# Splitting the attention maxima on GpSimd before they are turned, with TensorE's work in a step put in another order

## The chip, the cores and the metric

The kernel runs on 1 core of one Trainium2 chip. Its time is the device time of one launch in microseconds. The kernel before took 195.15 us in the median of 3 runs (194.71 to 197.24). The profiled execution is one further run, with a time of its own, 196.33 us, and a span of 194.6 us in the trace.

## The reference, cut to what matters

One layer of a Flamingo-like block on x of shape (16, 64, 256) (batch, channels, positions), with a context of the same shape. First cross attention with 8 heads of 8 channels each, then a gated feed-forward part whose matrices and activations are rounded to 8-bit floats.

```python
def _L0_xattn_ref(x, c, Wq, bq, Wk, bk, Wv, bv, Wo, bo):
    q = _proj(Wq, bq, x)          # einsum('oc,bct->bot') + bias
    k = _proj(Wk, bk, c)
    v = _proj(Wv, bv, c)
    ...                           # to (b, 8 heads, 256 positions, 8 channels)
    q = _rope(q, d_rope)          # rotates 4 of the 8 channels by cos and sin
    k = _rope(k, d_rope)
    scores = jnp.einsum('bhqd,bhkd->bhqk', q, k) / jnp.sqrt(jnp.float32(kc))
    p_attn = jax.nn.softmax(scores, axis=-1)
    out = jnp.einsum('bhqk,bhkd->bhqd', p_attn, v)
    ...
    return _proj(Wo, bo, out)

def _L0_ffn_ref(x, w_gating, w_linear):   # _qdot: both sides to float8_e4m3, bf16 out
    activations = jax.nn.gelu(_qdot(x, w_gating[0])) * _qdot(x, w_gating[1])
    return _qdot(activations, w_linear)

x = x + jnp.tanh(g_xattn[0]) * _L0_xattn_ref(_layernorm(x), ctx, ...)
x = x + jnp.tanh(g_ffn[0]) * _L0_ffn_ref(_layernorm(x), w_gating, w_linear)
```

The softmax needs, for each query, the largest score over its 256 keys.

## The kernel before, in words

**Tiling.** The 16 batch entries are 8 tiles of two entries (S = 2); a tile puts 2 x 64 channels on the 128 partitions. Everything is written out by hand, engine by engine: each engine runs a function `step(k, ...)` for k = -4 to 7 with an inner loop over j = 0 to 7, one j for each head. An engine takes its instructions strictly in this written order, and semaphores hold it where it needs another engine. So the order is set by nothing but the text of the five `step` functions. I call a pass of the outer loop "step k" below.

**A step in the middle** works on several tiles at once. For tile k it computes the scores (`scores`, L887), their exponentials (ScalarE, L612) and the products with V (`weigh`, L903). For tile k+1 it computes the same scores a first time only to find their maxima (`maximum_scores`, L874, reduced on VectorE at L715). For tile k+4 it projects queries and keys (`project_direct` and `project_rotated`, L837), for tile k+3 it splits them into three bf16 parts (ScalarE L559 and L563, GpSimd L420 and L425) that travel through DRAM to be laid out as rows (`parts_dram`). For tile k-1 it divides by the sums of the exponentials (VectorE L732 to L745) and applies the output matrix (L924). For tile k-2 it takes the second layer norm and turns the result (L933). GpSimd also rounds the feed-forward weights (`add_weights` L406, `round_weights` L411) from step 2 on.

**The maxima.** The reduction writes minus the maxima as columns, `max_cols`: queries on partitions, 16 rows (2 entries x 8 heads) in two halves of four heads. They are needed the other way round, as two extra rows of the query operand, so that the second score product subtracts them. `turn_maxima` (L913) is an f32 matmul against an identity into 16 partitions of the PSUM bank `misc`. ScalarE copies the result to bf16 (`take_max`, L578, the high part), VectorE subtracts that from the result (`lower`, L723, the low part), and two DMAs from the SP queue (`max_trip`, L321) put both into `q_exp`. Half 1 of tile k is turned in step k at j = 0, half 0 of tile k+1 in step k at j = 4. The scores of heads 0 and 4 wait for the DMAs of their half (`max_loaded`).

**Shared buffers.** The bank `misc` holds in turn the two direct projections, the turned maxima, the rotated projection, the output product and the turned rows; who wants it waits until the one before has been read. The two kinds of score products share a ring of three double banks: each fill takes the buffer of the fill three before it, so it waits until VectorE has reduced that one or ScalarE has taken its exponentials.

**GpSimd's order in step k** is: left-over of the first split for tile k+3 (L420, behind ScalarE's L559), the small norm operations for tile k-2 (L446 to L452), the product with cos for tile k+4 (L431), the second left-over (L425, behind ScalarE's L563), half a weight sum (L406, from step 2), half a weight rounding (L411, from step 4), the product with sin and the sum (L436, L441), the residual of tile k-1 (L456), and in steps 2 and 3 the rounding (L411) stands here, at the end.

## Time and profile before

| | before |
|---|---|
| median of 3 runs | 195.15 us (194.71 to 197.24) |
| profiled execution | 196.33 us, span 194.6 us |
| VectorE busy | 145.2 us (75%) |
| TensorE busy | 142.4 us (73%) |
| ScalarE busy | 118.8 us (61%) |
| GpSimd busy | 89.9 us (46%) |
| steps 1, 2 and 3 | 62.0 to 75.5, 75.5 to 89.1, 89.1 to 102.6 us |
| mean TensorE clock granted | 0.932 of full speed |

The span begins with loads and the first projections (up to 36 us), then come step -1 (36 to 48 us), steps 0 to 7 (48 to 153 us) and the feed-forward part (to 195 us). The profile's busy shares are means over all of it. In steps 1 to 6 VectorE, TensorE and ScalarE are each busy most of the time, and each waits for the others in turn. A slice of the page is 4.9 us long.

### The profile page before, as it was taken

The numbers are of one execution on the slowest core, as the hardware profiler recorded it, in microseconds if no ns is written. First come the engines' busy times: TensorE is split into PE (matmuls) and PEld (weight loads), VectorE is DVE, ScalarE is ACT, GpSimd is POOL, SyncE is SP. The second block draws the span as 40 slices with busy tenths as digits, with TensorE's granted clock in tenths as the row PEclk, the third lists the DMA queues.
The fourth block names the chain that finished last, engine by engine and source line by source line (L and its number), as shares of the span: only waits on it lengthen the run. The fifth ranks groups of instructions, "written<-read, shape, count | busy, mean of one in ns | idle before, by whom it ended". The sixth has DMA issues, their size and how long they took to land.

```text
span 194.6 us, 3793 instructions
## 1 busy us (share of the span) xinstructions
PE 142.4 (73%) x1364; PEld 68.6 (35%) x1364; DVE 145.2 (75%) x209; ACT 118.8 (61%) x201; POOL 89.9 (46%) x104
## 2 busy tenths in 40 slices
PE   0456088736997999899897896896978968289930
PEld 0142056502333443444342343442423333145520
DVE  6500699778568998988989989989861287668982
ACT  0055035241777877897888795774888967456710
POOL 8235608535143343598696796618439401300001
PEclk9999999975589999999999999997899999969985
DMA  4599969766594665844934856100000000000026
GB/s 92 172 333 309 270 195 188 141 151 117 122 181 82 139 125 104 166 87 89 198 81 113 149 104 148 26 5 0 5 3 0 3 0 2 0 0 3 0 54 162
DMA packets 22010, 20.03 MB, mean 103 GB/s; under 512 B 3132, under 2 KB 19644, under 8 KB 21992
## 3 DMA queue, kind: packets, MB, share of 16 engines
q1 hardware_dynamic: 19496, 15.85, 39.0%
q10 hardware_dynamic: 2448, 3.80, 6.6%
q8 instruction: 11, 0.18, 0.4%
q0 software_dynamic: 48, 0.13, 0.3%
q14 instruction: 7, 0.06, 0.1%
HBM read 12.31 MB, written 7.34 MB: 101 GB/s over the span
## 4 chain that ended last, share of the span: by engine, by line
PE 37%; issue 19%; DVE 14%; ACT 10%; SPq 7%; DMA 7%; POOL 2%; ACTq 1%; POOLq 0%
PE pv_ps L903 14%; DVE max_cols L715 8%; ACT probs L612 7%; PE ring L887 6%; PE ring L874 5%; DMA parts_dram<-parts 5%; PE misc L924 4%; PE misc L837 4%; DVE o_t L732 2%; SPq L328 2%; DMA x_sb<-in_x 2%; SPq L335 2%; SPq L296 2%; DVE stats L750 1%; PE ring L856 1%
## 5 line engine op out<-in xcount | busy, mean ns | idle before, releaser
L715 DVE TENSOR_REDUCE max_cols<-ring 128x4 f32<-128x1024 f32 x64 | 76.4, 1205 | 11.7 <-PE ring L874 11.5
L612 ACT ACTIVATE probs<-ring 128x1024 f32<-128x1024 f32 x64 | 64.5, 1018 | 17.2 <-PE ring L887 17.1
L903 PE MATMUL pv_ps<-probs,v_ext 128*32 128x256 f32 x512 | 35.7, 397 | 6.4 <-DVE o_t L732 4.3
L874 PE MATMUL ring<-k_exp,q_exp 48*128 48x256 bf16 x256 | 26.3, 290 | 7.4 <-ACT probs L612 5.1
L887 PE MATMUL ring<-q_exp,k_exp 50*128 50x256 bf16 x256 | 25.8, 284 | 0.3 <-DVE max_cols L715 0.3
L420 POOL TENSOR_TENSOR left<-qk,parts 128x512 f32<-128x512 f32 x8 | 9.8, 1222 | 30.4 <-ACT parts L559 27.1
L837 PE MATMUL misc<-xn_sb,w_proj 128*64 128x256 f32 x42 | 15.8, 503 | 7.9 <-DVE xn_sb L685 7.3
L903 PEld LDWEIGHTS pv_ps<-probs,v_ext 128*32 128x32 f32 x512 | 14.1, 111 | 19.7 <-issue 8.8
L874 PEld LDWEIGHTS ring<-k_exp,q_exp 48*128 48x128 bf16 x256 | 11.2, 99 | 16.2 <-ACT probs L612 10.3
L837 PE MATMUL misc<-ctx_sb,w_proj 128*64 128x256 f32 x42 | 15.9, 504 | 0.0
L887 PEld LDWEIGHTS ring<-q_exp,k_exp 50*128 50x128 bf16 x256 | 7.9, 96 | 20.2 <-issue 14.4
L406 POOL TENSOR_TENSOR w_sum<-w_stage,w_pow 128x1024 f32<-128x1024 f32 x6 | 14.1, 2352 | 0.0
L425 POOL TENSOR_TENSOR parts<-left,parts 128x512 bf16<-128x512 f32 x8 | 9.4, 1178 | 9.3 <-ACT parts L563 9.3
L631 ACT ACTIVATE ctx_sb<-ring 128x512 bf16<-128x512 f32 x16 | 9.8, 611 | 5.8 <-PE ring L999 5.7
L856 PE MATMUL ring<-w_proj,ctx_sb 128*128 128x128 f32 x32 | 7.9, 436 | 6.5 <-DMA ctx_sb<-in_ctx 6.5
L999 PE MATMUL ring<-xn_t,w_gate 128*128 128x512 bf16 x32 | 10.0, 396 | 2.3 <-ACT xn_t L592 1.8
L456 POOL TENSOR_TENSOR x_sb<-x_sb,attn_y 128x256 f32<-128x256 f32 x8 | 5.8, 728 | 12.3 <-ACT attn_y L572 12.3
L286 POOL DMA_DIRECT2D out<-x_sb x1 | 0.8, 828 | 22.4 <-DVE x_sb L808 22.4
L837 PEld LDWEIGHTS misc<-xn_sb,w_proj 128*64 128x64 f32 x42 | 5.9, 170 | 13.8 <-issue 13.2
L674 DVE BATCH_NORM_STATS2 stats<-x_sb 128x6 f32<-128x256 f32 x8 | 2.9, 408 | 10.3 <-DMA x_sb<-in_x 10.3
L924 PE MATMUL misc<-o_norm,w_out 128*128 128x256 f32 x32 | 9.0, 404 | 1.6 <-DVE o_norm L745 1.6
L856 PEld LDWEIGHTS ring<-w_proj,ctx_sb 128*128 128x128 f32 x32 | 7.0, 329 | 8.8 <-DMA ctx_sb<-in_ctx 7.3
(87 smaller groups left out, 244.3 us busy)
## 6 DMA issues: line engine op xcount, KB each, us to landing
q_exp<-parts_dram SPq DMA_DIRECT2D x16, 192.0 KB, 4.0
k_exp<-parts_dram SPq DMA_DIRECT2D x16, 192.0 KB, 4.4
w_stage<-in_w_gating ACTq DMA_DIRECT2D x2, 1024.0 KB, 9.1
parts_dram<-parts SPq DMA_DIRECT2D x32, 64.0 KB, 2.1
parts_dram<-parts SPq DMA_DIRECT2D x16, 96.0 KB, 4.1
parts_dram<-parts SPq DMA_DIRECT2D x8, 192.0 KB, 2.8
w_stage<-in_w_linear ACTq DMA_DIRECT2D x1, 1024.0 KB, 17.2
parts_dram<-parts SPq DMA_DIRECT2D x8, 128.0 KB, 2.5
```

What stands on the lines that cost most here:

```text
L406: nc.gpsimd.tensor_tensor(w_sum[:], half_of(w_stage[n], c), half_of(w_pow[n], c), ALU.add).then_inc(wts_sum, 1)
L420: nc.gpsimd.tensor_tensor(left1[:], qk[i % 2][:], parts[:, 0, :], ALU.subtract).then_inc(left_ready, 1)
L612: nc.scalar.activation(probs[:, j % 4].rearrange("p s r -> p (s r)"), ring_of("exp", k, j)[:], ACT.Exp, scale=SCORE_SCALE).then_inc(exp_do ...
L631: nc.scalar.activation(gelu_b[:, slot, at], ffn_ps[chunk][0], ACT.Gelu_apprx_tanh).then_inc(gelu_ready, 1)
L715: nc.vector.tensor_reduce(max_cols[:, half, :, 2 * h:2 * h + 2], ring_of("max", i, j)[:].rearrange("p (s c t) -> p s c t", s=S, c=KC), AX. ...
L837: mm = nc.tensor.matmul(dst[SIDE * n:SIDE * n + SIDE, :], w_proj[:, (2 * part + n) * SIDE:(2 * part + n + 1) * SIDE], src[:, cols(i, T)], ...
L856: mm = nc.tensor.matmul(v_bank(i)[:, c * P:(c + 1) * P], ctx_sb[:, i * T + c * P:i * T + (c + 1) * P], w_proj[:, V_COLS:V_COLS + P], start ...
L874: mm = nc.tensor.matmul(dst[:, (s * KC + c) * T:(s * KC + c + 1) * T], q_exp[i % 3][side, j * T + c * P:j * T + (c + 1) * P], k_exp[i % 3] ...
L887: mm = nc.tensor.matmul(dst[:, (s * KC + c) * T:(s * KC + c + 1) * T], k_exp[i % 3][side, at + c * P:at + (c + 1) * P], q_exp[i % 3][side, ...
L903: mm = nc.tensor.matmul(pv_ps[32 * g:32 * g + 32, m * T:(m + 1) * T], v_ext[:, (i * KC + c) * S * H + s * H + 4 * m + 2 * j + hl, :], prob ...
L924: mm = nc.tensor.matmul(misc[:, 0:T], w_out[:, m, :], o_norm[:, m, :], start=(m == 0), stop=(m == 1))
L999: mm = nc.tensor.matmul(dst, w[:, c * HID + f * P:c * HID + (f + 1) * P], xn_t[:, half, c, :], start=(c == 0), stop=(c == KC - 1))
```

## The change

GpSimd gets a function `split_max`: it copies the 16 columns of a half to bf16 (the high part), and subtracts that from the columns (the low part). Both stand in `max_split`, 32 columns. TensorE turns both with one bf16 matmul against a bf16 identity into 32 partitions, ScalarE copies these at once (`max_rows`), and VectorE's `lower` is gone. `lower` was the second reader of the turned maxima; now there is one.

TensorE's phases in a step are moved: the direct projection from j = 2 to j = 0, the turn of half 1 from j = 0 to j = 1, the rotated projection from j = 5 to j = 4, the turn of half 0 of the next tile from j = 4 to j = 5; ScalarE's copies are moved with them. One small cast (`ident_b`) is added on VectorE in the prologue. The two DMAs of a trip stay, with one wait ahead of them in place of two.

```diff
--- before.py
+++ after.py
...
@@ -117,8 +118,8 @@
         k_exp = [sb(f"k_exp{p}", [P, H * T], BF16) for p in range(3)]
         v_ext = sb("v_ext", [P, TILES * KC * S * H, 32], F32)
         max_cols = sb("max_cols", [P, 2, S, H], F32)
-        max_high = sb("max_high", [S * H, 2, P], BF16)
-        max_low = sb("max_low", [S * H, 2, P], BF16)
+        max_split = sb("max_split", [P, 2, MAX_ROWS, S * H], BF16)
+        max_rows = sb("max_rows", [MAX_ROWS * S * H, 2, P], BF16)
         probs = sb("probs", [P, 4, S, KC * T], F32)
         o_t = sb("o_t", [P, 2, T], F32)
         inv_sum = sb("inv_sum", [P, 2 * T // 32, 2], F32)
...
@@ -217,8 +218,9 @@
         expanded = [sem(f"expanded{p}") for p in range(2)]
         max_done = sem("max_done")
         reduced = sem("reduced")
-        maxhigh_ready = sem("maxhigh_ready")
-        maxlow_ready = sem("maxlow_ready")
+        high_ready = sem("high_ready")
+        low_ready = sem("low_ready")
+        maxrows_ready = sem("maxrows_ready")
         maxt_done = sem("maxt_done")
         max_loaded = [sem(f"max_loaded{n}") for n in range(2)]
         scores_done = sem("scores_done")
@@ -315,11 +317,11 @@
             def max_trip(i, half):
 
 
-                for n, (ready, rows) in enumerate(((maxhigh_ready, max_high), (maxlow_ready, max_low))):
-                    sp.wait_ge(ready, 2 * i + half + 1)
+                sp.wait_ge(maxrows_ready, 2 * i + half + 1)
+                for n in range(MAX_ROWS):
                     at = K_ROWS + n
                     sp.dma_start(q_exp[i % 3][at:at + SIDE + 1:SIDE, half * H * T // 2:(half + 1) * H * T // 2],
-                                 rows[:, half]).then_inc(max_loaded[half], 16)
+                                 max_rows[n * S * H:(n + 1) * S * H, half]).then_inc(max_loaded[half], 16)
 
             def store_terms(i, of_k, first, count, part):
 
@@ -451,6 +453,17 @@
                 pool.wait_ge(rstd2_ready, i + 1)
                 nc.gpsimd.tensor_tensor(shift2[:], minus_mean2[:], rstd2[:], ALU.mult).then_inc(shift2_ready, 1)
 
+            def split_max(i, half):
+
+
+                pool.wait_ge(reduced, H * i + 4 * (half + 1))
+                wait(pool, maxt_done, 2 * (i - 1) + half + 1)
+                cols_of = max_cols[:, half].rearrange("p s u -> p (s u)")
+                nc.gpsimd.tensor_copy(max_split[:, half, 0], cols_of).then_inc(high_ready, 1)
+                pool.wait_ge(high_ready, 2 * i + half + 1)
+                nc.gpsimd.tensor_tensor(max_split[:, half, 1], cols_of, max_split[:, half, 0],
+                                        ALU.subtract).then_inc(low_ready, 1)
+
             def residual(i):
                 pool.wait_ge(y_ready, i + 1)
                 nc.gpsimd.tensor_tensor(x_sb[:, cols(i, T)], x_sb[:, cols(i, T)], attn_y[:],
@@ -461,6 +474,8 @@
                     first_rstd(0, 0, 1)
                     first_rstd(1, 1, 2)
                     pool.wait_ge(b_loaded, 16 * B_DMAS)
+                if exps:
+                    split_max(k, 1)
                 if split:
                     split_first(k + 3)
                 if turned:
@@ -471,6 +486,8 @@
                     rotate_by_cos(k + 4)
                 if split and k >= 0:
                     split_second(k + 3)
+                if maxima:
+                    split_max(k + 1, 0)
                 if k >= 2:
                     add_weights((k - 2) // 2, k % 2)
                 if k >= 4:
@@ -575,7 +592,7 @@
             def take_max(i, half):
                 act.wait_ge(maxt_done, 2 * i + half + 1)
                 wait(act, max_loaded[half], MAX_LOADED * i)
-                nc.scalar.copy(max_high[:, half], turned_max).then_inc(maxhigh_ready, 1)
+                nc.scalar.copy(max_rows[:, half], turned_max).then_inc(maxrows_ready, 1)
 
             def apply_second(i):
 
@@ -594,13 +611,13 @@
 
             def step(k, project, split, bring, maxima, exps, finish, turned):
                 for j in range(H):
-                    if j == 0 and exps:
+                    if j == 1 and exps:
                         take_max(k, 1)
-                    if j == 2 and project:
+                    if j == 0 and project:
                         take_direct(k + 4)
-                    if j == 4 and maxima:
+                    if j == 5 and maxima:
                         take_max(k + 1, 0)
-                    if j == 5 and project:
+                    if j == 4 and project:
                         take_rotated(k + 4)
                     if j == 6 and finish:
                         take_y(k - 1)
@@ -702,6 +719,7 @@
             first_norm(EARLY, TILES)
             first_apply(2, EARLY, TILES)
             dve.wait_ge(ident_loaded, 16)
+            nc.vector.tensor_copy(ident_b[:], ident_f[:]).then_inc(ident_ready, 1)
             nc.vector.tensor_copy(ident_8[:], ident_f[:], saturate=False).then_inc(ident_ready, 1)
             for n in range(3):
                 weight_powers(n)
@@ -711,18 +729,10 @@
                 half, h = j // 4, j % 4
                 dve.wait_ge(max_done, H * i + j + 1)
                 if h == 0:
-                    wait(dve, maxt_done, 2 * (i - 1) + half + 1)
+                    wait(dve, low_ready, 2 * (i - 1) + half + 1)
                 nc.vector.tensor_reduce(max_cols[:, half, :, 2 * h:2 * h + 2],
                                         ring_of("max", i, j)[:].rearrange("p (s c t) -> p s c t", s=S, c=KC),
                                         AX.X, ALU.max, negate=True).then_inc(reduced, 1)
-
-            def lower(i, half):
-
-                dve.wait_ge(maxhigh_ready, 2 * i + half + 1)
-                wait(dve, max_loaded[half], MAX_LOADED * i)
-                nc.vector.tensor_tensor(max_low[:, half], turned_max, max_high[:, half],
-                                        ALU.subtract).then_inc(maxlow_ready, 1)
-
 
             blocks = o_t[:].rearrange("p s t -> p (s t)").rearrange("p (n r) -> p n r", r=32)
 
@@ -758,16 +768,12 @@
                 for j in range(H):
                     if maxima:
                         reduce_max(k + 1, j)
-                    if j == 0 and exps:
-                        lower(k, 1)
                     if j == 2 and finish:
                         divide(k - 1, 0)
                         divide(k - 1, 1)
                     if j == 3 and finish:
                         divide(k - 1, 2)
                         divide(k - 1, 3)
-                    if j == 4 and maxima:
-                        lower(k + 1, 0)
                     if j == 1 and turned:
                         second_stats(k - 2)
                         second_moments(k - 2)
@@ -908,15 +914,14 @@
 
             def turn_maxima(i, half):
                 if i == 0 and half == 0:
-                    pe.wait_ge(ident_loaded, 16)
-                pe.wait_ge(reduced, H * i + 4 * (half + 1))
-                nc.tensor.matmul(turned_max, max_cols[:, half].rearrange("p s u -> p (s u)"), ident_f[:],
+                    pe.wait_ge(ident_ready, 1)
+                pe.wait_ge(low_ready, 2 * i + half + 1)
+                nc.tensor.matmul(turned_max, max_split[:, half].rearrange("p n r -> p (n r)"), ident_b[:],
                                  start=True, stop=True).then_inc(maxt_done, 1)
 
             def turned_taken(count):
 
-                wait(pe, maxhigh_ready, count)
-                wait(pe, maxlow_ready, count)
+                wait(pe, maxrows_ready, count)
 
             def out_projection(i):
                 pe.wait_ge(onorm_ready, i + 1)
@@ -928,7 +933,7 @@
 
                 pe.wait_ge(xn2_ready, i + 1)
                 if i == 0:
-                    pe.wait_ge(ident_ready, 1)
+                    pe.wait_ge(ident_ready, 2)
                 for c in range(KC):
                     mm = nc.tensor.matmul(misc[:, c * P:(c + 1) * P], xn2_8[i % 2][:, c * P:(c + 1) * P],
                                           ident_8[:], start=True, stop=True)
@@ -945,29 +950,33 @@
                                 pe.wait_ge(v_ready, 2 * TILES)
                                 pe.wait_ge(gates_ready, 2)
                         maximum_scores(k + 1, j)
-                    if j == 0 and exps:
+                    if j == 0 and project:
+                        wait(pe, xt_ready, k - 2)
+                        turned_taken(2 * k + 1)
+                        wait(pe, direct_taken, 2 * (k + 4))
+                        wait(pe, rotated_taken, k + 4)
+                        wait(pe, y_ready, k - 1)
+                        project_direct(k + 4)
+                    if j == 1 and finish:
+                        weigh(k - 1, 3)
+                    if j == 1 and exps:
+                        if project:
+                            pe.wait_ge(direct_taken, 2 * (k + 4) + 2)
                         wait(pe, rotated_taken, min(k + 4, TILES))
                         wait(pe, y_ready, k - 1)
                         wait(pe, xt_ready, k - 2)
                         turn_maxima(k, 1)
-                    if j == 1 and finish:
-                        weigh(k - 1, 3)
-                    if j == 2 and project:
+                    if j in (3, 5, 7) and exps:
+                        weigh(k, j // 2 - 1)
+                    if j == 4 and project:
+                        pe.wait_ge(direct_taken, 2 * (k + 4) + 2)
                         turned_taken(2 * k + 2)
-                        wait(pe, direct_taken, 2 * (k + 4))
-                        wait(pe, rotated_taken, k + 4)
-                        project_direct(k + 4)
-                    if j == 4 and maxima:
+                        project_rotated(k + 4)
+                    if j == 5 and maxima:
                         if project:
-                            pe.wait_ge(direct_taken, 2 * (k + 4) + 2)
+                            pe.wait_ge(rotated_taken, k + 5)
                         turned_taken(2 * k + 2)
                         turn_maxima(k + 1, 0)
-                    if j in (3, 5, 7) and exps:
-                        weigh(k, j // 2 - 1)
-                    if j == 5 and project:
-                        pe.wait_ge(direct_taken, 2 * (k + 4) + 2)
-                        turned_taken(2 * k + 3 if maxima else 0)
-                        project_rotated(k + 4)
                     if j == 6 and finish:
                         if project:
                             pe.wait_ge(rotated_taken, k + 5)
```

**GpSimd, the end of step 2 and the beginning of step 3.** Each line is one instruction; `max_split` is the new tile. Before:

```order
L406 TENSOR_TENSOR w_sum<-w_stage,w_pow 128x1024 [waits wts_pow]
L436 TENSOR_TENSOR by_sin<-rope_b,rope_sb 128x256 [waits rotated_taken]
L441 TENSOR_TENSOR qk<-by_cos,by_sin 128x256 [waits cos_done,sin_done,part0_ready,left_ready]
L456 TENSOR_TENSOR x_sb<-x_sb,attn_y 128x256 [waits y_ready]
L411 TENSOR_TENSOR w_gate<-w_sum,w_pow 128x1024 [waits wts_sum]
L420 TENSOR_TENSOR left<-qk,parts 128x512 [waits part2_ready,part1_ready,part0_ready,qk_ready]
```

After:

```order
L427 TENSOR_TENSOR parts<-left1,parts 128x512 [waits part1_ready,left_ready]
L462 CAST max_split<-max_cols 128x16 [waits maxt_done,reduced]
L464 TENSOR_TENSOR max_split<-max_cols,max_split 128x16 [waits high_ready]
L408 TENSOR_TENSOR w_sum<-w_stage0,w_pow0 128x1024 [waits wts_pow]
L438 TENSOR_TENSOR by_sin<-rope_b,rope_sb 128x256 [waits rotated_taken]
L443 TENSOR_TENSOR qk0<-by_cos,by_sin 128x256 [waits cos_done,sin_done,part0_ready,left_ready]
L469 TENSOR_TENSOR x_sb<-x_sb,attn_y 128x256 [waits y_ready]
L413 TENSOR_TENSOR w_gate8<-w_sum,w_pow0 128x1024 [waits wts_sum]
L462 CAST max_split<-max_cols 128x16 [waits maxt_done,reduced]
L464 TENSOR_TENSOR max_split<-max_cols,max_split 128x16 [waits high_ready]
L422 TENSOR_TENSOR left1<-qk0,parts 128x512 [waits part2_ready,part1_ready,part0_ready,qk_ready]
```

One pair stands behind the second left-over (L425 before, L427 now) and ahead of the weight sum; the other stands behind the residual and the weight rounding, ahead of the next step's first left-over.

**TensorE, from the last scores of step 2 to the second scores of step 3.** L887 (now L893) are scores, L874 (L880) maximum scores, L913 (L919) the turn, L837 (L843) projections, L903 (L909) the products with V. Before:

```order
L887 MATMUL ring<-q_exp,k_exp 128x256 x3
L874 MATMUL ring<-k_exp,q_exp 128x256 [waits exp_done,expanded0]
L874 MATMUL ring<-k_exp,q_exp 128x256 x3
L913 MATMUL misc<-ident_f,max_cols 16x128 [waits xt_ready,reduced,y_ready,rotated_taken]
L887 MATMUL ring<-q_exp,k_exp 128x256 [waits reduced,max_loaded0]
L887 MATMUL ring<-q_exp,k_exp 128x256 x3
L874 MATMUL ring<-k_exp,q_exp 128x256 [waits exp_done]
L874 MATMUL ring<-k_exp,q_exp 128x256 x3
L903 MATMUL pv_ps<-probs,v_ext 32x256 [waits exp_done]
L903 MATMUL pv_ps<-probs,v_ext 32x256 x7
L887 MATMUL ring<-q_exp,k_exp 128x256 [waits reduced]
```

After:

```order
L880 MATMUL ring<-k_exp,q_exp 128x256 x3
L843 MATMUL misc<-xn_sb,w_proj 64x256 [waits y_ready,rotated_taken,ctx_loaded,direct_taken,xn_ready,maxrows_ready,xt_ready]
L843 MATMUL misc<-ctx_sb,w_proj 64x256
L843 MATMUL misc<-xn_sb,w_proj 64x256
L843 MATMUL misc<-ctx_sb,w_proj 64x256
L893 MATMUL ring<-q_exp,k_exp 128x256 [waits reduced,max_loaded0]
L893 MATMUL ring<-q_exp,k_exp 128x256 x3
L880 MATMUL ring<-k_exp,q_exp 128x256 [waits exp_done]
L880 MATMUL ring<-k_exp,q_exp 128x256 x3
L909 MATMUL pv_ps<-probs,v_ext 32x256 [waits exp_done]
L909 MATMUL pv_ps<-probs,v_ext 32x256 x7
L919 MATMUL misc<-ident_b,max_split 32x128 [waits xt_ready,y_ready,low_ready,rotated_taken,direct_taken]
```

The projection now stands ahead of the step's first scores, and the turn behind the products with V; it waits for GpSimd's low part (`low_ready`) in place of VectorE's reduction, and for ScalarE's copies of the projection (`direct_taken`).

## Rows read from the trace of the kernel before

**Rows 1.** The page: busy time by engine, and the granted TensorE clock in 40 slices.

```profile
PE 142.4 (73%) x1364; PEld 68.6 (35%) x1364; DVE 145.2 (75%) x209; ACT 118.8 (61%) x201; POOL 89.9 (46%) x104
...
PEclk9999999975589999999999999997899999969985
```

**Rows 2.** The page: the chain that ended last, shares of the span.

```profile
PE 37%; issue 19%; DVE 14%; ACT 10%; SPq 7%; DMA 7%; POOL 2%; ACTq 1%; POOLq 0%
```

**Rows 3.** Waits: waiting group, releaser, total us, times, longest us.

```profile
ACT probs L612 <- PE ring L887: 17.1, 21, 2.6
```

**Rows 4.** Groups by form: busy us, mean ns of one, idle before and its releasers.

```profile
L913 PE MATMUL misc<-ident_f,max_cols 128*16 128x128 f32 x32 | 6.8, 299 | 4.2 <-ACT qk L534 2.7 <-DVE max_cols L715 0.7 <-ACT xn_t L592 0.3
...
L723 DVE TENSOR_TENSOR max_low<-misc,max_high 16x128 bf16<-16x128 f32 x16 | 4.3, 267 | 2.8 <-ACT max_high L578 2.8
```

**Rows 5.** Timeline, first half of step 3: start us, us, engine, line, operation.

```profile
88.14 0.28 PE L933 MATMUL misc<-ident,xn 128*128 128x128 fp8e4 x2
...
88.36 0.39 PE L887 MATMUL ring<-q_exp,k_exp 50*128 50x256 bf16 x4
...
88.59 0.38 PE L874 MATMUL ring<-k_exp,q_exp 48*128 48x256 bf16 x4
...
88.79 1.02 ACT L612 ACTIVATE probs<-ring 128x1024 f32<-128x1024 f32 x1
...
89.09 0.38 PE L913 MATMUL misc<-ident_f,max_cols 128*16 128x128 f32 x2
...
89.40 0.39 PE L887 MATMUL ring<-q_exp,k_exp 50*128 50x256 bf16 x4
...
89.87 0.39 PE L874 MATMUL ring<-k_exp,q_exp 48*128 48x256 bf16 x4
...
91.74 0.43 PE L837 MATMUL misc<-xn_sb,w_proj 128*64 128x256 f32 x1
...
92.02 1.19 DVE L715 TENSOR_REDUCE max_cols<-ring 128x4 f32<-128x1024 f32 x1
...
92.75 0.39 PE L887 MATMUL ring<-q_exp,k_exp 50*128 50x256 bf16 x4
...
93.06 0.48 ACT L530 ACTIVATE rope_a<-misc,b_proj 128x256 f32<-128x256 f32 x1
...
93.78 1.03 ACT L612 ACTIVATE probs<-ring 128x1024 f32<-128x1024 f32 x1
...
93.98 1.07 PE L903 MATMUL pv_ps<-probs,v_ext 128*32 128x256 f32 x16 [0.61 <-DVE o_t L732]
```

**Rows 6.** Timeline, TensorE in the second half of step 3, columns as above.

```profile
96.82 1.07 PE L903 MATMUL pv_ps<-probs,v_ext 128*32 128x256 f32 x16
...
97.82 0.43 PE L837 MATMUL misc<-xn_sb,w_proj 128*64 128x256 f32 x1
...
98.41 0.39 PE L887 MATMUL ring<-q_exp,k_exp 50*128 50x256 bf16 x4
...
101.87 0.39 PE L887 MATMUL ring<-q_exp,k_exp 50*128 50x256 bf16 x4
```

**Rows 7.** Timeline, GpSimd in step 3, columns as above.

```profile
94.53 0.23 POOL L446 TENSOR_SCALAR spread<-moments 128x1 f32<-128x1 f32 x1
94.84 0.22 POOL L447 TENSOR_SCALAR minus_mean<-moments 128x1 f32<-128x1 f32 x1
...
97.09 1.17 POOL L425 TENSOR_TENSOR parts<-left,parts 128x512 bf16<-128x512 f32 x1 [0.43 <-ACT parts L563]
...
98.21 2.34 POOL L406 TENSOR_TENSOR w_sum<-w_stage,w_pow 128x1024 f32<-128x1024 f32 x1
...
102.78 2.37 POOL L411 TENSOR_TENSOR w_gate<-w_sum,w_pow 128x1024 bf16<-128x1024 f32 x1
```

**Rows 8.** Timeline, step 6 at the lower clock and beside GpSimd, columns as above.

```profile
133.52 1.61 PE L903 MATMUL pv_ps<-probs,v_ext 128*32 128x256 f32 x16 [0.88 <-DVE o_t L732]
...
134.76 1.01 DVE L740 TENSOR_TENSOR o_t<-o_t,inv_sum 128x256 f32<-128x256 f32 x1
```

3 lines of the change are left out of this document (2 added, 1 removed).

## The prediction

> **What bounds the kernel now.** I read the busy shares first. VectorE and TensorE are busy 75% and 73% of the span, GpSimd only 46% [rows 1]. That GpSimd has room is a mean; what counts is when it is free. Next the chain that ended last: TensorE has 37% of it, VectorE 14%, ScalarE 10%, and GpSimd 2% [rows 2]. So GpSimd is hardly on the path, and a change that puts it there has to be looked at with care. The waits say that ScalarE stands 17.1 us for score products, 21 times [rows 3]: in the steps the engines hand each other the three ring buffers, and what delays TensorE delays all. Then I went through one step in the order of time [rows 5, 6, 7]. In its first half the chain is exponentials of head 7, reductions on VectorE, the transpose of the sums, and only then TensorE's `weigh` at 93.98; in the second half it is TensorE itself.
>
> I count two moments: s, the start of the last score product of the step before (88.36), and W, the start of `weigh(k, 0)` (93.98) [rows 5]. W is s + 5.62; the next s is 101.87, W + 7.89 [rows 6]; a step takes 13.51.
>
> **What is removed.** VectorE loses 16 subtractions of 0.267, 4.3 us busy [rows 4]. TensorE's turn was two f32 passes with 0.31 from its start to the next product (89.09 to 89.40); two single-pass products of the same width take 0.22 together (88.14 to 88.36) [rows 5], so the new turn takes 0.11 and saves 0.20, twice a step. ScalarE's copies stay two a step and keep their width. One VectorE cast more stands in the prologue, where VectorE prepares weights ahead of the first reduction; without that cover it would cost some 0.2. The two DMAs of a trip stay; their queue is below.
>
> **What is added: a pair of small GpSimd instructions, 16 times.** The trace has no such pair with 16 columns. Nearest are one-column operations: 0.23, with the next starting 0.31 after, and 0.22 [rows 7]. I take 0.31 + 0.22, that is 0.53 of GpSimd's time, and 0.05 more until TensorE sees it, since sixteen columns are still next to nothing beside the fixed part. Bounds: 0.44 with no gap at all, and 1.07 if each instruction takes twice VectorE's 0.267 [rows 4]. The Trainium skill, page GPSIMD Engine Reference, section 4.1 Engine selection, speaks against the move: it has elementwise work with two inputs about twice as slow on GpSimd as on VectorE. By that rule the pair would lie at the upper bound, which is priced as a rival below.
>
> **Half 0 of the next tile, in the second half of a step.** GpSimd does the pair behind the second left-over (L425), which begins when ScalarE has written part 1; the instruction behind it starts at 98.21, that is W + 4.23 [rows 7]. So the low part is there at W + 4.23 + 0.53 + 0.05 = W + 4.8. TensorE comes to the turn when `weigh(k, 1)` is issued, at 97.82 or W + 3.84 [rows 6]; the rotated projection, moved ahead, fits in a gap where the next fill waits for an exponential. It stands there for 1.0, turns (0.11), and issues `scores(k, 5)` at W + 4.9, where it did so at 98.41, W + 4.43 [rows 6]. That is 0.45 later, and everything behind is queued: the score products, the output product, two more `weigh`. The gain from the shorter turn is inside this. In step 4, which has no rotated projection, the scores came at W + 3.84 before, so the loss is 1.05.
>
> **The first half, with the projection in front.** It starts where the turn did, s + 0.73 (89.09), and takes 1.01 (91.74 to 92.75) [rows 5]. ScalarE gets it at about s + 1.86 and needs 0.72 for two copies (93.06 to 93.78), so the first exponential starts at s + 2.58 and ends at s + 3.60. The ring makes the maximum product of head 2 wait for it: before, such a product began 0.06 behind (88.79 + 1.02 = 89.81, 89.87). It begins at s + 3.66, and its reduction 0.43 later (88.36 to 88.79), at s + 4.09. Before, the reduction began at 92.02, s + 3.66 [rows 5]. That is 0.43 later, and W with it. In steps 1 and 2 no rows were turned just before, the projection starts some 0.2 earlier, and the loss is 0.25. The relief of VectorE buys nothing here, since the reduction waits for its product.
>
> **Half 1 in steps 3 and 4: behind the weight rounding.** This is the largest term. At the end of steps 2 and 3 GpSimd rounds half the gate weights (L411): 102.78 + 2.37 = 105.15, or W + 11.17 [rows 7]. The first pair pushes this back by 0.53, the second pair follows: low part at W + 11.17 + 0.53 + 0.53 + 0.05 = W + 12.3. TensorE comes to this turn after the projection, a score product (0.23, 88.36 to 88.59), a maximum product (0.31, taken like the old turn) and a `weigh` (1.00, 96.82 to 97.82): s + 0.73 + 1.01 + 0.23 + 0.31 + 1.00 = s + 3.28, with s at W + 7.89 + 0.45, so W + 11.6 [rows 5, 6]. It waits 0.7; in step 4, without the projection, 1.1. Behind it in TensorE's queue are the second scores and the maximum product of head 2: its reduction starts 0.11 + 0.23 + 0.43 after the low part, and W' comes 1.96 after that (92.02 to 93.98). W' = W + 15.0 where it was W + 13.5: 1.5 more from step 2 to 3, and again from 3 to 4. In steps 1, 2 and 5 GpSimd is through in time.
>
> **Queues.** SP waits for the trip of half 0 ahead of the second and third sends of tile k+3. It is released later in a step: the turn now stands behind one `weigh` more (1.00) and the wait (1.0), so by some 2 us. I put that at nothing, since the readers of these stores come a step later; if that slack is gone, ScalarE's L559 is late next. Step -1 and step 0: the turn of tile 0 now waits for GpSimd's second left-over and the cos product, but the projection no longer stands among step 0's scores. No row shows either alone; I take nothing, with bounds of -0.5 (the projection's 1.01, half of it free) and +1.5 (the left-over's 1.17 and a pair's 0.53 less what is covered). Step 7: nothing, up to +0.5. In steps 5 and 6 the weight sum no longer runs beside VectorE's multiplication, 1.01 there [rows 8]; I take 0.15 back each.
>
> **Sum.** 0.25 (to W of step 1) + 0.45 + 0.25 (to step 2) + 1.5 + 1.5 + 1.05 (to step 5) - 0.3 = 4.7 us. The profiled execution took 196.33 with a span of 194.6; it would take 201.0. The median of the runs is 195.15, 1.2 less, so I forecast **199.9 us**.
>
> **Rivals.** (a) *The waits fall into idle time.* ScalarE and VectorE idle between products anyway [rows 3], and if ScalarE's part 1 comes earlier relative to TensorE, most of the 1.0 at half 0 vanishes. Left are the two late roundings, half of the 3.0: 196.7. (b) *Faster.* If GpSimd's pair is done before TensorE asks, the shorter turns count: two of 0.20 in each of 8 steps, 3.2, giving 192. The point where it decides is the low part at W + 3.84 in place of W + 4.8. For it: TensorE leads the chain [rows 2]. Against it: the left-over that stands in front ends at 98.26, past that point [rows 7]. (c) *The clock falls too.* In slices where TensorE has stood, the granted clock falls to half (two of the 40 slices read 5) [rows 1], and in step 6 a `weigh` took 1.61 after a wait, not 1.07 [rows 8]. With some 1.0 for a fall (that 0.54 and two or three score products), three falls in steps 3 to 5 make 203. The page TensorE: Matmul & The Clock Gate of the Trainium skill, section HAM oscillation — how this bites in real kernels, tells of kernels whose every round brings the array back to the low clock after a stand. By that rule each of the new waits could bring a fall. (d) *GpSimd's instructions at the upper bound*: 0.54 more for a pair, once to W of steps 2 and 5 and twice to W of steps 3 and 4, where two pairs stand ahead: six times, 3.2 us, so 203.1. (e) *It does not do what it says*: one product in place of two and a subtraction less are plain in the program's order; no chance.
>
> **Chances.** Forecast 0.48, with its own range of 198.3 to 201.8; (a) 0.20; (b) 0.13; (c) 0.12; (d) 0.07. 2% is 3.9 us, about what a measurement of this kernel can tell from no change, so the borders are 191.2 and 199.05; I lay them a little inward for faster. A fifth of the forecast's case and all of (a) count as same, with a little of (b): faster 0.11, same 0.32, slower 0.57. The range, 195.8 to 203.6, leaves out (b) and the worst of (c) and (d).
>
> **What would show it.** The turn's group is 16 instructions of about 0.22 shown length in place of 32. GpSimd's pair takes 0.45 to 0.6. The second half of steps 1 to 3: TensorE idle about 1.0 ahead of the turn, released by GpSimd, then W to s of 8.3. Steps 3 and 4 begin with L413 (the rounding) still running, the turn waits for it, and W to W' is 15.0. The first exponential of a step starts behind the two copies. What would make it wrong: no TensorE wait on GpSimd, a pair that takes over 1 us, or a ScalarE wait on the stores to DRAM.

## The result and the profile after

The changed kernel takes 201.81 us in the median of four runs (201.18 to 202.46), the kernel before 195.67 (194.71 to 197.24) on the same chip. The ratio is 1.029 with a 95% interval of 1.0231 to 1.035: slower by some 6 us. The forecast was 199.9, with a range to 203.6. The profiled execution took 201.71 with a span of 199.9, so 5.3 of span more than before. Ratios and their intervals, here and below, leave out runs in a slower state (as a rule over 1.5% above the fastest of their kernel), while medians and spans of times are of all runs.

From the page of the changed kernel: busy time by engine, the granted TensorE clock in 40 slices, and the chain that ended last.

```profile
PE 134.8 (67%) x1345; PEld 67.9 (34%) x1348; DVE 143.0 (72%) x194; ACT 119.9 (60%) x201; POOL 96.0 (48%) x136
...
PEclk9999556955999999999999699999999999859985
...
PE 26%; issue 20%; POOL 15%; ACT 10%; SPq 9%; DVE 9%; DMA 8%; ACTq 1%; POOLq 1%
```

TensorE is busy 7.6 us less than in [rows 1] and VectorE 2.2 less: the relief is there (3.3 of TensorE's in the turns, 6.8 to 3.5). But GpSimd, busy only two points more, went from 2% of the chain [rows 2] to 15%. The next fence has the groups by form (busy us, mean ns of one, idle before and its releaser): the turn, GpSimd's two instructions, and ScalarE's copy.

```profile
L919 PE MATMUL misc<-ident_b,max_split 128*32 128x128 bf16 x16 | 3.5, 221 | 12.3 <-POOL max_split L464 12.1 <-ACT qk L551 0.3
L464 POOL TENSOR_TENSOR max_split<-max_cols,max_split 128x16 bf16<-128x16 f32 x16 | 3.5, 218 | 1.3
L462 POOL CAST max_split<-max_cols 128x16 bf16<-128x16 f32 x16 | 3.4, 215 | 7.7 <-DVE max_cols L733 7.7
L595 ACT CAST max_rows<-misc 32x128 bf16<-32x128 f32 x16 | 4.0, 252 | 9.9 <-PE misc L919 9.6
```

From the list of waits (total us, times, longest):

```profile
DVE max_cols L733 <- PE ring L880: 19.8, 27, 3.9
...
ACT probs L629 <- PE ring L893: 11.5, 9, 2.2
```

And from the page of the kernel before, the group of reductions:

```profile
L715 DVE TENSOR_REDUCE max_cols<-ring 128x4 f32<-128x1024 f32 x64 | 76.4, 1205 | 11.7 <-PE ring L874 11.5
```

TensorE idles 12.3 us ahead of its sixteen turns, 12.1 of them for GpSimd, where before the group idled 4.2 and never for GpSimd [rows 4]. VectorE, which was relieved, stands 19.8 for the products that it reduces, before 11.5: the time it won is spent waiting. ScalarE's stand of [rows 3] is 11.5.

Half of the 12.1 is a single wait, in step -1, where the pair stands behind the second left-over and the product with cos:

```profile
46.25 0.26 PE L919 MATMUL misc<-ident_b,max_split 128*32 128x128 bf16 x1 [5.95 <-POOL max_split L464]
```

W of step 0 came at 53.19 all the same, 0.31 earlier than before. The other seven waits, in steps 0 to 4, are 0.65 to 0.95 each and 6.1 together.

One step in the order of time (start us, us, engine, line), step 3 of the changed kernel. First GpSimd, then TensorE.

```profile
99.64 1.16 POOL L427 TENSOR_TENSOR parts<-left,parts 128x512 bf16<-128x512 f32 x1
100.75 0.20 POOL L462 CAST max_split<-max_cols 128x16 bf16<-128x16 f32 x1
101.03 0.22 POOL L464 TENSOR_TENSOR max_split<-max_cols,max_split 128x16 bf16<-128x16 f32 x1
...
105.78 2.37 POOL L413 TENSOR_TENSOR w_gate<-w_sum,w_pow 128x1024 bf16<-128x1024 f32 x1
108.08 0.21 POOL L462 CAST max_split<-max_cols 128x16 bf16<-128x16 f32 x1
108.37 0.22 POOL L464 TENSOR_TENSOR max_split<-max_cols,max_split 128x16 bf16<-128x16 f32 x1
```

```profile
101.40 0.22 PE L919 MATMUL misc<-ident_b,max_split 128*32 128x128 bf16 x1 [0.95 <-POOL max_split L464]
...
108.74 0.22 PE L919 MATMUL misc<-ident_b,max_split 128*32 128x128 bf16 x1 [0.92 <-POOL max_split L464]
...
111.54 1.86 PE L909 MATMUL pv_ps<-probs,v_ext 128*32 128x256 f32 x16 [0.74 <-DVE o_t L742]
```

Half 0: the pair stands behind the second left-over, and TensorE waits 0.95 for it. Half 1: it stands behind the weight rounding, and TensorE waits 0.92. The last row is `weigh(4, 0)`, W of step 4, which takes 1.86 at the lower clock.

The table has the time from W to the next W in the profiled execution of the kernels that the text compares by step; the last column runs from the W of step 6 to the start of the last `weigh`. A star marks a stretch in which the granted clock was at its lower level for a time (its mean over the stretch is 0.66 to 0.97, and 1.00 in all others).

| kernel | 0 | 1 | 2 | 3 | 4 | 5 | 6, 7 |
|---|---|---|---|---|---|---|---|
| before | 13.66* | 13.30 | 13.52 | 13.52 | 12.86 | 13.16 | 20.29* |
| after | 14.28 | 14.07 | 15.00 | 15.00 | 14.98* | 12.85 | 19.26 |
| e1 pair early | 12.62 | 13.21 | 14.56 | 15.12* | 15.69* | 12.84 | 19.27 |
| e2 rounding late | 14.83* | 14.06 | 14.29 | 13.98 | 13.98 | 12.84 | 19.27 |
| e3 both | 12.63 | 13.15 | 13.67 | 13.36 | 13.09 | 15.38* | 19.26 |
| e4 split on VectorE | 12.63 | 13.15 | 13.67 | 13.58 | 14.44* | 18.19* | 25.05* |
| e7 both, projection back | 12.24 | 12.84 | 13.37 | 13.36 | 13.08 | 12.85 | 19.26 |
| e9, the kernel of e7 | 13.00* | 12.84 | 13.36 | 13.36 | 15.38* | 12.85 | 19.26 |
| e8 both, filled | 13.27* | 13.17 | 13.67 | 13.37 | 13.34 | 12.84 | 19.93 |
| e10 projection back alone | 14.44* | 13.75 | 14.99 | 15.00* | 15.07* | 12.84 | 19.27 |
| e12 two spare copies | 14.71 | 14.87* | 15.55 | 15.54* | 15.33* | 12.84 | 19.27 |

Before to after the W of step 0 came 0.31 earlier, the columns differ by +0.62, +0.77, +1.48, +1.48, +2.12, -0.31 and -1.03, and +0.48 came behind the last `weigh`: 5.3.

### The profile page after: what moved, and what is told of

It is laid out like the page before. It is cut to its first block, busy times and chain, and to the rows that moved or that the text cites. A ratio compares the mean times of both kernels' runs of the same rounds, so it can differ in the third digit from the quotient of the medians.

```text
span 199.9 us, 3766 instructions
## 1 busy us (share of the span) xinstructions
PE 134.8 (67%) x1345; PEld 67.9 (34%) x1348; DVE 143.0 (72%) x194; ACT 119.9 (60%) x201; POOL 96.0 (48%) x136
## 4 chain that ended last, share of the span: by engine, by line
PE 26%; issue 20%; POOL 15%; ACT 10%; SPq 9%; DVE 9%; DMA 8%; ACTq 1%; POOLq 1%
PE pv_ps L909 10%; DMA parts_dram<-parts 6%; ACT probs L629 5%; PE ring L893 5%; DVE max_cols L733 4%; POOL parts L427 3%; PE misc L929 3%; PE ring L880 3%; SPq L337 2%; POOL w_sum L408 2%; POOL w_gate L413 2%; SPq L330 2%; DVE o_t L742 2%; ACT parts L580 2%; PE misc L843 2%
## 5 line engine op out<-in xcount | busy, mean ns | idle before, releaser
L733 DVE TENSOR_REDUCE max_cols<-ring 128x4 f32<-128x1024 f32 x64 | 76.1, 1210 | 20.2 <-PE ring L880 19.8
L629 ACT ACTIVATE probs<-ring 128x1024 f32<-128x1024 f32 x64 | 64.2, 1022 | 12.4 <-PE ring L893 11.5
L909 PE MATMUL pv_ps<-probs,v_ext 128*32 128x256 f32 x512 | 35.0, 392 | 7.7 <-DVE o_t L742 4.9
L880 PE MATMUL ring<-k_exp,q_exp 48*128 48x256 bf16 x256 | 25.4, 281 | 11.4 <-ACT probs L629 9.7
L893 PE MATMUL ring<-q_exp,k_exp 50*128 50x256 bf16 x256 | 25.1, 279 | 0.0
L909 PEld LDWEIGHTS pv_ps<-probs,v_ext 128*32 128x32 f32 x512 | 14.1, 110 | 20.5 <-issue 8.8
L843 PE MATMUL misc<-xn_sb,w_proj 128*64 128x256 f32 x42 | 15.2, 486 | 7.3 <-DVE xn_sb L702 7.3
L880 PEld LDWEIGHTS ring<-k_exp,q_exp 48*128 48x128 bf16 x256 | 10.6, 97 | 20.5 <-ACT probs L629 15.6
L843 PE MATMUL misc<-ctx_sb,w_proj 128*64 128x256 f32 x42 | 15.2, 486 | 0.0
L893 PEld LDWEIGHTS ring<-q_exp,k_exp 50*128 50x128 bf16 x256 | 8.7, 95 | 14.5 <-issue 10.9
L427 POOL TENSOR_TENSOR parts<-left,parts 128x512 bf16<-128x512 f32 x8 | 9.4, 1177 | 7.1 <-ACT parts L580 7.0
L919 PE MATMUL misc<-ident_b,max_split 128*32 128x128 bf16 x16 | 3.5, 221 | 12.3 <-POOL max_split L464 12.1
L1008 PE MATMUL ring<-xn_t,w_up 128*128 128x512 bf16 x32 | 10.4, 411 | 0.0
L595 ACT CAST max_rows<-misc 32x128 bf16<-32x128 f32 x16 | 4.0, 252 | 9.9 <-PE misc L919 9.6
```

The source lines that it names most:

```text
L427: nc.gpsimd.tensor_tensor(parts[:, 2, :], left1[:], parts[:, 1, :], ALU.subtract).then_inc(part2_ready, 1)
L629: nc.scalar.activation(probs[:, j % 4].rearrange("p s r -> p (s r)"), ring_of("exp", k, j)[:], ACT.Exp, scale=SCORE_SCALE).then_inc(exp_do ...
L733: nc.vector.tensor_reduce(max_cols[:, half, :, 2 * h:2 * h + 2], ring_of("max", i, j)[:].rearrange("p (s c t) -> p s c t", s=S, c=KC), AX. ...
L843: mm = nc.tensor.matmul(dst[SIDE * n:SIDE * n + SIDE, :], w_proj[:, (2 * part + n) * SIDE:(2 * part + n + 1) * SIDE], src[:, cols(i, T)], ...
L880: mm = nc.tensor.matmul(dst[:, (s * KC + c) * T:(s * KC + c + 1) * T], q_exp[i % 3][side, j * T + c * P:j * T + (c + 1) * P], k_exp[i % 3] ...
L893: mm = nc.tensor.matmul(dst[:, (s * KC + c) * T:(s * KC + c + 1) * T], k_exp[i % 3][side, at + c * P:at + (c + 1) * P], q_exp[i % 3][side, ...
```

## Experiments

My theory after the result: the loss is GpSimd's queue alone, in two places (half 0 behind the second left-over, half 1 behind the roundings). Rivals: the moved phases or the longer queue of TensorE cost it, or the pair's own length does. Each ratio below is to runs of the kernel before on the same chip: chip 0 for e5 to e8, chip 6 for the others.

### e1: the pair of half 0 ahead of the second left-over

```diff
+                if maxima and k < 0:
+                    split_max(k + 1, 0)
                 if split and k < 0:
                     split_second(k + 3)
...
+                if maxima and k >= 0:
+                    split_max(k + 1, 0)
                 if split and k >= 0:
                     split_second(k + 3)
-                if maxima:
-                    split_max(k + 1, 0)
```

> The changed kernel with one thing moved: GpSimd does the pair for half 0 ahead of the second left-over (L427), where it stood idle, not behind it. Theory (the place in GpSimd's queue makes TensorE wait): the wait of 0.95 us ahead of this turn goes in steps 0 to 4, but in steps 3 and 4 the wait behind the weight rounding sets the end, so only steps 1, 2 and 5 gain: about 0.45, 0.2 and 1.05, and up to 1 in step -1. 199.5 to 200.3 us. Rival (the moved projection and ScalarE's order cost the time, the waits fall into idle time): 201.5 to 202, as the changed kernel.

Measured: 200.28 us (197.63 to 203.09), 1.0153 of before, interval 1.0047 to 1.0259. In the list of waits TensorE's wait for GpSimd is down from 12.1 us in eight waits to this line:

```profile
PE misc L921 <- POOL max_split L464: 2.2, 2, 1.4
```

The two that are left are the turns behind the roundings. By the table, steps 0 and 1 are 1.66 and 0.86 shorter than after, step 2 by 0.44. So half 0 had a price in step 0 too. The wait of 5.95 in step -1 is gone as well, and W of step 0 stands at 53.21 for 53.19: that wait had cost nothing in W.

### e2: the two weight roundings one step later

```diff
                 if exps:
                     split_max(k, 1)
+                if k in (3, 4):
+                    round_weights(0, (k - 1) % 2)
...
-                if k in (2, 3):
-                    round_weights(0, k % 2)
```

> The changed kernel with the other thing moved: in steps 3 and 4 GpSimd rounds the gate weights (2.37 us) behind the pair for half 1, not ahead of it. Theory: TensorE's waits of 0.65 and 0.92 ahead of these two turns go, steps 2 to 3 and 3 to 4 are 0.6 and 1.0 us shorter: 200.0 to 200.5 us. If the fall of the clock in step 4 hangs on this wait, up to 1 us more. Rival (waits fall into idle time): 201.5 to 202.

Measured: 199.58 us (198.93 to 200.32), 1.0202, interval 1.0127 to 1.0277. Steps 2 and 3 are 0.71 and 1.02 shorter than after, for 0.6 and 1.0 expected; steps 0 and 1 are not (14.83 with a lower clock, 14.06). Step 4 took 13.98, 1.00 less than after: no fall of the clock came there.

### e3: both moves

The edits of e1 and e2 together.

> Both moves together: GpSimd still does all the splitting, but no pair stands behind a long instruction. Theory: steps 1 to 4 lose only what the projection in front costs (0.25 to 0.43 each), steps 4 and 5 gain 1.5 and 1.05 over the changed kernel: 196.5 to 198 us. The gains of the two moves add up to more than their sum, since each wait hides the other. Rival (phases): over 200.

Measured: 197.69 us (195.14 to 199.43), 1.0026, interval 0.9972 to 1.0081: no difference from before. TensorE's wait for GpSimd is gone from the list of waits. The loss of the change is thus where two entries stand in GpSimd's order. Of the change's 2.9% over before, the first move alone gives back 1.4 points, the second 0.9, both together 2.6. The intervals of e1 and e2 overlap that of the change, so each single share is rough; the interval of e3 does not.

### e4: the same split and turn, the pair on VectorE

`split_max` is the same code with `nc.vector`, called in VectorE's step behind the reduction of heads 3 and 7.

```diff
                         reduce_max(k + 1, j)
+                        if j % 4 == 3:
+                            split_max(k + 1, j // 4)
```

> The changed kernel with the pair on VectorE, right behind the fourth and eighth reduction, and not on GpSimd at all. Theory: no wait of TensorE on a late split; left are the projection in front (some 1 us in all) and two small VectorE operations of about 0.2 for one removed: 196 to 198 us, close to the run with both moves. Rival (VectorE is so full that two small operations more cost as much as the waits): 199 or more. Rival (phases): over 200.

Measured: 207.26 us (206.37 to 209.04), 1.0618, interval 1.0528 to 1.0707. The expectation is missed by 10 us. Steps 0 to 2 are those of e3 to the hundredth, so TensorE did not wait and the pair is cheap there; step 3 is 0.22 longer than in e3, and the loss grows from step 4 on, where a weight sum and a rounding follow each other on GpSimd. From the timeline of e4, VectorE and then GpSimd:

```profile
113.16 1.51 DVE L727 CAST max_split<-max_cols 128x16 bf16<-128x16 f32 x1
114.70 0.66 DVE L729 TENSOR_TENSOR max_split<-max_cols,max_split 128x16 bf16<-128x16 f32 x1
...
122.10 0.18 DVE L729 TENSOR_TENSOR max_split<-max_cols,max_split 128x16 bf16<-128x16 f32 x1
122.19 2.58 DVE L745 TENSOR_TENSOR o_t<-o_t,inv_sum 128x256 f32<-128x256 f32 x1
```

```profile
112.29 2.35 POOL L413 TENSOR_TENSOR w_up<-w_sum,w_pow 128x1024 bf16<-128x1024 f32 x1
...
122.11 2.38 POOL L413 TENSOR_TENSOR w_up<-w_sum,w_pow 128x1024 bf16<-128x1024 f32 x1
```

A cast of sixteen columns takes 1.51 us and ends, at 114.67, as GpSimd's rounding ends at 114.64. The subtraction that takes 0.18 when nothing stands beside it takes 0.66, beside GpSimd's residual (L458, 114.60 to 115.33). The multiplication by the reciprocals is held from 122.19 to 124.77, to the end of the next rounding at 124.49 and 0.28 more; in [rows 8] its like took 1.01 when it began late in a weight sum. The split on VectorE moved these operations on to the stretches where GpSimd streams weights. Before, `lower` read PSUM for one of its operands and took 0.267 in the mean [rows 4], also in the middle of a rounding:

```profile
89.27 2.37 POOL L411 TENSOR_TENSOR w_gate<-w_sum,w_pow 128x1024 bf16<-128x1024 f32 x1
...
90.15 0.27 DVE L723 TENSOR_TENSOR max_low<-misc,max_high 16x128 bf16<-16x128 f32 x1
```

The Trainium skill, page GPSIMD Engine Reference, section 8 Key points, says that GpSimd shares its SBUF interfaces with VectorE and that VectorE instructions with two SBUF inputs, or in a mode that uses two ports, contend with it. The rows of L745 and L729, with two SBUF inputs each, agree. No run here says in which mode the cast ran. Nor does a run say how the 10 us divide: in e4 the granted clock was also at its lower level for most of step 5 (mean 0.66) and for a part of steps 6 and 7 (0.86).

### e5: the moved phases without the new split

The kernel before, with TensorE's and ScalarE's order of the change, and VectorE's `lower` moved along behind the reductions of heads 1 and 5.

```diff
-                    if j == 0 and exps:
+                    if j == 1 and exps:
                         lower(k, 1)
...
-                    if j == 4 and maxima:
+                    if j == 5 and maxima:
                         lower(k + 1, 0)
```

> The split of before (two products and two ScalarE copies for each turn, VectorE's lower) with TensorE's phases of the change: direct projection first, second-half turn behind scores (k,4), first-half turn behind scores (k,7), ScalarE's order of copies to match. My theory: the phases alone cost only what the projection in front takes from the turn of the second half, and the GpSimd pair is what costs, so this kernel stands at before plus 0 to 1.5 us, near 197 against the change's 201.8. Rival, the phases cost by themselves: a turn that comes one or two score products later holds weigh(k,0), and the kernel is at 199 to 201 though GpSimd does nothing of the split.

Measured: 207.67 us (206.18 to 210.69), 1.0581, interval 1.0503 to 1.0659. My theory is wrong here and the rival is too small: the phases alone cost 12 us (a fall of the clock in step 4 and more at the end among them). From its list of waits, and then from VectorE's timeline of step 3:

```profile
DVE max_low L723 <- ACT max_high L578: 6.4, 11, 3.0
```

```profile
91.67 0.28 DVE L723 TENSOR_TENSOR max_low<-misc,max_high 16x128 bf16<-16x128 f32 x1 [0.26 <-ACT max_high L578]
...
99.28 0.28 DVE L723 TENSOR_TENSOR max_low<-misc,max_high 16x128 bf16<-16x128 f32 x1 [0.27 <-ACT max_high L578]
```

With the old split VectorE stands for ScalarE's copy of the turned maxima, and behind it stand the reductions and the sums that release `weigh`. Where the turn comes later in the step, the copy comes behind an exponential (1.02 us). `lower` waits 6.4 us in all, where the group of before has 2.8 [rows 4]; 4.1 of it are two waits of steps 4 and 7, and in steps 1 to 3 it is some 0.27, mostly twice a step. These steps measure 14.13, 14.64 and 14.37, 0.83 to 1.12 over before, with the clock at its upper level. Against e3, which has nearly the same order on TensorE and no `lower`, they are 0.97 to 1.01 longer, and two `lower` with a wait each are 1.1. So in these steps the moved phases are good only because the split no longer needs VectorE behind the turn. Steps 4 to 7 lose another 8.1 over before, with falls of the clock in step 4 and behind step 5; their causes are not separated.

### e6: the new split with the old phases

> GpSimd's pair, one product and one copy for each turn as in the change, but TensorE's phases of before (second-half turn first in the step, then the direct projection and the first-half turn behind scores (k,4), with it ScalarE's order of copies). My theory: TensorE then comes to each turn 1 to 3 us ahead of the pair and stands there, so the kernel is slower than the change, 205 to 215 us: the moved phases are what keeps the price of the pair at 5 us. Rival: the pair sets the time wherever the turn stands, and the kernel is within 1 us of the change's 201.8.

TensorE and ScalarE in the order of before, the rest as in the change. Measured: 226.49 us (225.84 to 229.34), 1.1556, interval 1.1506 to 1.1606. The direction of my theory holds, the size not (205 to 215). The list of waits:

```profile
PE misc L919 <- POOL max_split L464: 30.6, 15, 6.1
```

TensorE waits at 15 turns of 16, 18.5 us more than in the change, and it ran at the lower level in more stretches: the mean granted clock was 0.819, against 0.899. Neither half of the change can be had alone; they cost 12 and 31 us singly and 6 together.

### e7 and e9: both moves, and the direct projection back to j = 2

```diff
-                    if j == 0 and project:
+                    if j == 2 and project:
...
                         project_direct(k + 4)
```

> e3_both_moved (pair ahead of the weight multiplications on GpSimd, round_weights moved one step later for the two tiles) and the direct projection back behind scores (k,2). My theory: the projection in front holds the scores of a step by its 0.7 us and gives nothing back, so without it the kernel is 0.5 to 1.5 us under e3, 195.5 to 197 us. Rival: the scores wait for their ring buffers anyway, the projection lies in that wait, and the time is that of e3 within 0.5 us, or above it since the projection now stands in front of the turn of the second half.

Measured: 193.38 us (193.05 to 197.11), 0.9876, interval 0.9828 to 0.9925. That is under the 195.5 to 197 expected and would be a win, so the kernel went again with more runs:

> The kernel of e7_both_direct2 once more (pair ahead of the weight multiplications, two weight roundings one step later, direct projection behind scores (k,2)), to settle by more runs whether it beats the kernel before and e3_both_moved. My theory: e3's profiled run had a clock fall of 2.5 us and e7's had none, the projection is worth 1 us, so with more runs the kernel stands at 193 to 195.5 us, faster than before by 0.5 to 1.5%. Rival: four runs were lucky, and it stands at 195.5 to 197, no different from before or from e3.

Measured: 196.17 us (193.74 to 199.50), 1.0011, interval 0.9971 to 1.0051. The rival holds: it does not beat before. The two profiled executions of this one kernel took 193.05 and 196.17, and the table shows where: steps 1, 2, 3, 5 and the last column agree to 0.01, and step 4 took 13.08 and 15.38; step 0 differs too, 12.24 and 13.00 with a lower clock. Outside the table, W of step 0 came 0.97 later in e9, and 0.9 less lay behind the last `weigh`. In step 4, `weigh(4, 0)` and the one behind it, of e7 and then of e9:

```profile
104.29 1.07 PE L911 MATMUL pv_ps<-probs,v_ext 128*32 128x256 f32 x16 [0.82 <-DVE o_t L744]
107.13 1.07 PE L911 MATMUL pv_ps<-probs,v_ext 128*32 128x256 f32 x16
```

```profile
106.01 1.76 PE L911 MATMUL pv_ps<-probs,v_ext 128*32 128x256 f32 x16 [0.82 <-DVE o_t L744]
109.98 1.93 PE L911 MATMUL pv_ps<-probs,v_ext 128*32 128x256 f32 x16
```

Both stood 0.82 ahead of the same `weigh`; in one the clock fell and in the other it didn't. This fall cost 2.3 us, and the kernel's order alone doesn't set where one comes. The two runs were on chips 0 and 6: three of e7's four times lie within 193.05 to 193.48, of e9's eleven only one is below 195. Whether the chips or chance set these apart is open; e7's win is not confirmed. The projection's price is the difference of e3 and e7 in steps 0 to 2: 0.39 + 0.31 + 0.30, the 1 us that was expected.

### e8: work laid into TensorE's waits

```diff
+            def fill_wait(i, j):
+                ring_free("exp", i, j)
+                for _ in range(10):
+                    nc.tensor.matmul(ring_of("exp", i, j)[:, 0:P], ident_b[:], ident_b[:], start=True, stop=True)
...
                     if j in (3, 5, 7) and exps:
+                        if j == 3 or k == TILES - 1:
+                            fill_wait(k, j)
                         weigh(k, j // 2 - 1)
```

> e3_both_moved with ten spare products of a 128x128 identity into the next score buffer ahead of weigh(k,0) of each step and ahead of each weigh of the last step, whose results nothing reads (some 0.5 us of work at the full clock laid into waits of TensorE). My theory: the granted clock fell to its lower level in a step where TensorE had stood, at 1 to 2.5 us each time; with work in the stand the falls in steps 3 to 6 are gone, and the kernel is 1 to 2.5 us under e3, near 196, with a smaller spread of its runs. Rival: the falls stay or move elsewhere, and the spare products only lengthen TensorE's queue, for 0 to 3 us more than e3.

Measured: 197.15 us (195.09 to 199.06), 1.0023, interval 0.9976 to 1.0069, the same as e3 (1.0026). In the profiled execution no slice of steps 1 to 6 is at the lower level; the fall of 2.5 us that e3 showed in step 5 isn't there. But one came ahead of step 0 (its W is 54.37, in e3 52.79), the steps 4 and 6 to 7 took 0.25 and 0.67 more, and the spread is hardly smaller (4.0 us for 4.3). Whether the filling keeps the clock up can't be told from this run, since e7 had no fall either. The gain isn't there.

### e10: the projection back, alone

The edit of e7 in the change itself, GpSimd's order untouched.

> The change with the direct projection alone moved back behind scores (k,2) on TensorE and ScalarE; GpSimd's order as in the change. My theory: 0.3 us comes back in each of three steps (0.9 in all), but in step 3 the turn of the second half waits for a weight rounding on GpSimd, the projection lay inside that wait, and taking it out moves the wait to the turn; so 200 to 202 us against the change's 201.8. Rival, the effects add up: e7 stood 4.3 us under e3, and this kernel stands as far under the change, near 197.5.

Measured: 202.35 us (201.06 to 205.30), 1.036, interval 1.0322 to 1.0398. The rival is out: effects don't add. The time is just above the 200 to 202 expected, and its interval overlaps that of the change. Step 1 is 0.32 shorter than after, and steps 2 and 3 are not shorter by anything (14.99, 15.00): in step 3 the turn of half 1 waits for GpSimd's rounding wherever the projection stands, so the projection in front was hidden there.

### e11: both moves with the old phases

> GpSimd's pair at its earliest (as in e3_both_moved, roundings one step later too), one product and one copy a turn, and TensorE's and ScalarE's phases of the kernel before. My theory: the low part of half 0 is there at W + 2.8 and TensorE asks at about W + 1.6; that of half 1 is there some 1.5 us behind TensorE's asking too; over seven steps that is 8 to 18 us above e7, 203 to 212 us. So the turns had to move for any GpSimd split. Rival: with the pair early the old places do as well, and the time is within 1.5 us of e7.

Measured: 201.56 us (201.06 to 203.32), 1.0354, interval 1.0307 to 1.0401, 0.0343 over e9, some 6.7 us. It is below my 203 to 212, but far from e9: TensorE waits 14.6 us for the pair, 15 times. So the turns had to be later for a split on GpSimd, also with the pair at its earliest.

### e12: two spare copies ahead of each pair

```diff
+                nc.gpsimd.tensor_copy(spare[:, 0], cols_of)
+                nc.gpsimd.tensor_copy(spare[:, 1], cols_of)
                 nc.gpsimd.tensor_copy(max_split[:, half, 0], cols_of).then_inc(high_ready, 1)
```

> The change with two spare copies of the maxima ahead of each of GpSimd's 16 pairs (nothing reads them), 0.28 us of GpSimd's time each, 0.56 a pair. My theory: where TensorE waits for the pair the whole 0.56 reaches W, once each on the way to W of steps 2 and 5 (and 1, whose turn waited 0.7), twice to W of steps 3 and 4: 3.4 to 4.5 us, so 205 to 206.5 against 201.8. Rival: the waits are set by the left-over or the weight instructions in front and the pair itself is covered, 0 to 1.5 us more.

Measured: 206.08 us (203.61 to 209.49), 1.0529, interval 1.0471 to 1.0587. The median lies in the expected span, but not for the reason given. GpSimd in step 3 of this kernel:

```profile
102.00 0.20 POOL L463 CAST spare<-max_cols 128x16 bf16<-128x16 f32 x1
102.13 0.20 POOL L464 CAST spare<-max_cols 128x16 bf16<-128x16 f32 x1
102.27 0.20 POOL L465 CAST max_split<-max_cols 128x16 bf16<-128x16 f32 x1
102.55 0.22 POOL L467 TENSOR_TENSOR max_split<-max_cols,max_split 128x16 bf16<-128x16 f32 x1
```

Copies that don't wait for each other follow at 0.13 and 0.14; the 0.28 in a pair holds the wait for the first result. So 0.27 was added to a pair, not 0.56. Steps 2 and 3 grew by 0.55 and 0.54: twice 0.27. That is the count of the prediction (the first pair pushes the rounding back, the second follows it), confirmed in size. The profiled execution is 1.9 over that of the change, six times 0.27 being 1.6; the median is 4.3 over, and its runs spread by 6 us, so the rest is no price of the copies that these runs can show.

## Why the prediction was right or wrong

**The mechanism of half 1 in steps 3 and 4** held: 1.48 and 1.48 for 1.5 and 1.5. The turn waits behind the rounding (0.65 and 0.92 for 0.7 and 1.1), e2 gives it back, and e12 adds twice what a pair grew. The projection in front, put at 0.25, 0.25 and 0.43, cost 0.39, 0.31 and 0.30 (e3 less e7).

**The pair** was put at 0.53 with 0.05 until TensorE sees it. It is 0.28 + 0.18 = 0.46 (100.75 to 101.03, and 101.03 to the next instruction at 101.21), and the turn starts 0.19 behind that. The sum came out nearly alike (0.58 and 0.65). Rival (d), twice VectorE's 0.267 an instruction, is out. Beside each other the subtraction of 16 columns takes 218 ns on GpSimd, and 0.18 on VectorE when nothing disturbs it (e4). By the Trainium skill's page GPSIMD Engine Reference, section 4.1 Engine selection, it would be about twice as slow; at this size the trace shows 1.2 times. The prediction put the whole pair at twice VectorE's time by that rule, but that section of the Trainium skill has one-input operations at roughly the same rate, so the rule bears on the subtraction alone.

**Half 0** was to lose 0.45 by a wait of 1.0. The waits were 0.95 in steps 1 to 4, and W to W' of step 1 grew by 0.77 for 0.70. e1 gives back 0.86 in step 1, which is then 0.09 shorter than before.

**Step 0 and the queue of SP were mis-sized.** I took W of step 0 to W of step 1 as 0.25 longer and put SP's later release "at nothing", naming ScalarE's cast of part 0 as what would be late next. It was 0.62 longer, and that with a `weigh` at the lower clock in before:

```profile
53.50 1.94 PE L903 MATMUL pv_ps<-probs,v_ext 128*32 128x256 f32 x16
```

The next product began at 55.37, 1.87 behind, where at the upper level it is 1.00. Without these 0.87 the step grew by 1.49. Two rows of before, then the rows of the change, and last the same cast in e1:

```profile
47.76 1.92 SPq L328 DMA_DIRECT2D parts_dram<-parts  x3
...
52.07 0.62 ACT L559 CAST parts<-qk 128x512 bf16<-128x512 f32 x1 [1.12 <-DMA parts_dram<-parts]
```

```profile
46.83 1.20 SPq L323 DMA_DIRECT2D q_exp<-max_rows  x2
48.07 1.29 SPq L337 DMA_DIRECT2D parts_dram<-parts  x2
49.41 1.92 SPq L330 DMA_DIRECT2D parts_dram<-parts  x3
...
53.73 0.62 ACT L576 CAST parts<-qk 128x512 bf16<-128x512 f32 x1 [0.91 <-DMA parts_dram<-parts]
```

```profile
52.74 0.60 ACT L578 CAST parts<-qk 128x512 bf16<-128x512 f32 x1
```

That is the step of the prediction that failed: the slack behind the trip. There was none in step 0, and the trace of before says so: its cast of part 0 already waits 1.12 for a store. The stores behind the trip went out 1.65 later in the change, and the cast started 1.66 later. In e1 the trip went out at 44.49 and these stores from 47.06, 2.35 earlier, and the cast waited for nothing. A ScalarE wait on the stores was also among the prediction's own signs of being wrong. What it cost: the second `weigh` of step 0 comes 0.74 later behind W than in e1, and the third another 0.92 later, behind the turn's wait of 0.73; together that is the 1.66 that e1 takes back there. e1 moves the pair of half 0 in step -1 and in step 0 alike, so the parts are read from the rows and no run separates them. The missed 1.24 lies inside the +1.5 that the prediction gave as a bound for steps -1 and 0. That it took nothing for the wait in step -1 held: the 5.95 did not delay W of step 0.

**Step 4** was put at +1.05 and was +2.12. e2, which has the same wait for half 0 and no fall there, took 13.98, so the wait cost 1.12 and the fall 1.00. The windows show it (length, busy times, granted clock, DMA share, GB/s):

```profile
110.00:112.00 2.00, 0.86 (x12) 0.49 (x16) 1.97 (x4) 1.78 (x3) 1.02 (x1) 0.92 0.22 66
112.00:114.00 2.00, 2.00 (x24) 0.85 (x17) 1.89 (x3) 0.03 (x1) 1.56 (x5) 0.50 1.04 207
114.00:116.00 2.00, 1.73 (x24) 0.78 (x24) 1.60 (x2) 2.00 (x3) 0.35 (x1) 0.73 1.01 166
```

TensorE was busy 0.86 of 2.00, and then the clock was at 1.2 GHz, not 2.4. **Steps 6 and 7** were put at -0.15 and gave -1.03: the fall that before had in step 6 [rows 8] isn't in after. These two cancel, and the 0.87 of before's fall in step 0 hides most of the 1.24 missed there. That the sum was low by only 0.6 in the span (5.3 for 4.7) is therefore in part luck.

**Rival (a)**, waits that fall into idle time, is out: TensorE's waits were as long as forecast, and W moved by what was forecast for them in steps 1 to 3. **Rival (b)** would have needed the pair ahead of the left-over; e3 and e7 have it there. Steps 0 to 4 of e7, without a fall, take 64.89 together, those of before 66.86, or 65.99 less the 0.87 of its fall: 1.1 of the 3.2, and no more than the projection in front costs e3. **Rival (c)**, falls in steps 3 to 5: one came, not three. The Trainium skill, page TensorE: Matmul & The Clock Gate, section HAM oscillation — how this bites in real kernels, tells of a kernel whose every wait for DMA, longer ones than these seven, brought a fall. The prediction carried that over to its short waits, and the trace doesn't agree for them: the seven waits of 0.65 to 0.95 brought one fall, and e7 and e9 show the same wait with and without.

**Open.** What decides whether a wait of 0.8 us is followed by a fall was not settled. After is over e7 by 2.04, 1.23, 1.63, 1.64 and 1.90 in steps 0 to 4, which GpSimd's order, the projection and one fall account for; where the falls of an execution come, up to 3 us of it, is known only as a spread.

## What to carry to other kernels

An engine at 46% busy isn't free at the moment that counts: ask what stands in its queue in front of the small operation, and put the small one ahead of the long ones (here two moved entries gave back the 6 us, as near as the runs can tell). A place for a step on one engine and the engine of its input belong together: the moved phases and the moved split each cost more alone (12 and 31 us) than both (6). Before a kernel is called faster by 1%, compare two profiled executions of it step by step; 193.05 and 196.17 were the same program.

## What the runs showed of the hardware

- Small VectorE operations on SBUF can be held by a GpSimd instruction that runs beside them, and then end within 0.3 us behind its end. Beside one of 2.36 us a 16-column cast took 1.51 us, not 0.18, and a multiplication of 256 columns 2.58 (e4); in the changed kernel the same multiplication takes 0.41 to 0.43 where no weight sum or rounding stands beside it. A subtraction with one operand in PSUM was not held (0.27, before).
- GpSimd's 16-column operations show 0.20 and 0.22 us, but independent ones follow each other at 0.13.
- One fall of the granted clock cost 0.9 to 2.5 us in a step of 13 (0.87 before, 1.00 after, 2.3 in e9, 2.5 in e3). One execution of a kernel had it in step 4, another of the same kernel had none in steps 0 to 7.
